# The last two chunks of a fused attention and FFN kernel: FFN and output projections placed in other gaps, the last one in parts of 256 columns

## What was changed

FFN and output projections of chunks 28 to 31 are placed otherwise between the scores and attention products of chunks 30 and 31, on TensorE, ScalarE and VectorE, with a new list of banks. The second half of the last output projection is made in two parts of 256 columns, in banks of their own, and VectorE multiplies and adds each part. On the SyncE queue the last transpose comes after a store and a load.

```diff
@@ bank_orders
-    for c in (NC - 2, NC - 1):
-        quarters(c, 0, 1)
-        lend((0, 1), two("F", c - 2))
-        quarters(c, 2, 3)
-        lend((0, 1), two("O", c - 2))
-    lend((0, 1, 2, 3, 4, 5, 0, 1), two("F", NC - 2, NC - 1) + two("O", NC - 2, NC - 1))
+    f, o = two("F", *range(NC - 4, NC)), two("O", *range(NC - 4, NC))
+    quarters(NC - 2, 0, 1)
+    lend((0, 1), f[:2])
+    quarters(NC - 2, 2, 3)
+    lend((2, 0, 1), f[2:3] + o[:2])
+    quarters(NC - 1, 0, 1)
+    lend((0, 1), f[3:5])
+    quarters(NC - 1, 2, 3)
+    lend((0, 1, 2, 3, 4, 5, 0, 1, 2, 3), o[2:4] + f[5:] + o[4:] + [("O", NC - 1, 2)])
@@ SyncE queue
-            ao_transpose(sync, NC - 1)
             store(sync, NC - 3)
             load_xr(sync, NC - 1)
+            ao_transpose(sync, NC - 1)
             store(sync, NC - 2)
...
-            sync.wait_ge(S["dve_last"], 1)
+            sync.wait_ge(S["dve_last"], 2)
@@ VectorE (chunks 30 and 31 written out; y = 30, z = 31)
+            attn_out(v, y, 0, step)
+            attn_out(v, y, 1, step)
+            masked(v, y, 2)
+            ffn_out(v, y - 1, 0)
+            masked(v, y, 3)
+            gate(v, y - 1, 0)
+            proj_out(v, y - 2, 0)
+            proj_out(v, y - 2, 1)
+            attn_out(v, y, 2, step)
+            attn_out(v, y, 3, step)
+            masked(v, z, 0)
+            masked(v, z, 1)
+            ffn_out(v, y - 1, 1)
+            gate(v, y - 1, 1)
+            ffn_out(v, y, 0)
+            gate(v, y, 0)
+            attn_out(v, z, 0, step)
+            attn_out(v, z, 1, step)
+            masked(v, z, 2)
+            masked(v, z, 3)
+            proj_out(v, y - 1, 0)
+            proj_out(v, y - 1, 1)
+            ffn_out(v, y, 1)
+            attn_out(v, z, 2, step)
+            attn_out(v, z, 3, step)
+            gate(v, y, 1)
+            ffn_out(v, z, 0)
+            gate(v, z, 0)
+            ffn_out(v, z, 1)
+            gate(v, z, 1)
+            proj_out(v, y, 0)
+            proj_out(v, y, 1)
+            proj_out(v, z, 0)
+            v.wait_ge(S["pool_add"], pair(y, 1))
+            landed(v, f"xr_in{z % XR}", z // XR)
+            for q in range(2):
+                n = slice(512 + q * 256, 768 + q * 256)
+                v.wait_ge(S["pe_o"], pair(z, 1) + q)
+                v.tensor_tensor(tb[:, n], banks[bank["O", z, 1 + q]][:, 0:256], gg[z % 2][:, n], ALU.mult).then_inc(S["dve_o"], 1)
+                v.wait_ge(S["dve_o"], pair(z, 1) + q)
+                v.tensor_tensor(xr[z % XR][:, n], tb[:, n], xr[z % XR][:, n], ALU.add).then_inc(S["dve_last"], 1)
@@ ScalarE
+            exponent(a, y, 0)
+            exponent(a, y, 1)
+            tanh(a, y - 2, 0)
+            tanh(a, y - 2, 1)
+            exponent(a, y, 2)
+            exponent(a, y, 3)
+            tanh(a, y - 1, 0)
+            exponent(a, z, 0)
+            exponent(a, z, 1)
+            tanh(a, y - 1, 1)
+            tanh(a, y, 0)
+            exponent(a, z, 2)
+            exponent(a, z, 3)
+            tanh(a, y, 1)
+            tanh(a, z, 0)
+            tanh(a, z, 1)
@@ TensorE
-            for c in (NC - 2, NC - 1):
-                scores(t, c, 0)
-                scores(t, c, 1)
-                attend(t, c - 1, 2)
-                attend(t, c - 1, 3)
-                ffn(t, c - 2, 0)
-                ffn(t, c - 2, 1)
-                scores(t, c, 2)
-                scores(t, c, 3)
-                attend(t, c, 0)
-                attend(t, c, 1)
-                o_project(t, c - 2, 0)
-                o_project(t, c - 2, 1)
-            attend(t, NC - 1, 2)
-            attend(t, NC - 1, 3)
...
+            scores(t, y, 2)
+            scores(t, y, 3)
+            attend(t, y, 0)
+            attend(t, y, 1)
+            ffn(t, y - 1, 0)
+            o_project(t, y - 2, 0)
+            o_project(t, y - 2, 1)
+            scores(t, z, 0)
+            scores(t, z, 1)
+            attend(t, y, 2)
+            attend(t, y, 3)
+            ffn(t, y - 1, 1)
+            ffn(t, y, 0)
+            scores(t, z, 2)
+            scores(t, z, 3)
+            attend(t, z, 0)
+            attend(t, z, 1)
+            o_project(t, y - 1, 0)
+            o_project(t, y - 1, 1)
+            ffn(t, y, 1)
+            attend(t, z, 2)
+            attend(t, z, 3)
+            ffn(t, z, 0)
+            ffn(t, z, 1)
+            o_project(t, y, 0)
+            o_project(t, y, 1)
+            o_project(t, z, 0)
+            for q in range(2):
+                bank_free(t, ("O", z, 1 + q))
+                p = banks[bank["O", z, 1 + q]][:, 0:256]
+                for kc in range(8):
+                    n = kc * 1024 + 512 + q * 256
+                    i = t.matmul(p, aot[z % 2][:, kc * 128:(kc + 1) * 128], wo[:, n:n + 256],
+                                 start=(kc == 0), stop=(kc == 7))
+                i.then_inc(S["pe_o"], 1)
```

More of the change, by code:

```diff
@@ L577, in vector_program @@
             proj_out(v, 2, 0)
-            for c in range(5, NC):
+            for c in range(5, NC - 2):
                 nxt = c < NC - 4
@@ L601, in vector_program @@
                     quantised(v, c + 4)
-            proj_out(v, NC - 3, 1)
-            attn_out(v, NC - 1, 2, step)
-            attn_out(v, NC - 1, 3, step)
-            for c in (NC - 2, NC - 1):
[L606 to L614, removed]
@@ L615, in vector_program @@
-            v.wait_ge(S["dve_o"], pair(c, 1))
-            r = xr[c % XR][:, 512:1024]
-            v.tensor_tensor(r, tt[1], r, ALU.add).then_inc(S["dve_last"], 1)
+            y, z = NC - 2, NC - 1
+            proj_out(v, y - 3, 1)
+            attn_out(v, y - 1, 2, step)
+            attn_out(v, y - 1, 3, step)
+            masked(v, y, 0)
+            masked(v, y, 1)
+            ffn_out(v, y - 2, 0)
+            gate(v, y - 2, 0)
+            ffn_out(v, y - 2, 1)
+            gate(v, y - 2, 1)
@@ L1164, in tensor_program @@
                 o_project(t, c - 2, 1)
-            for c in (NC - 2, NC - 1):
-                scores(t, c, 0)
-                scores(t, c, 1)
-                attend(t, c - 1, 2)
-                attend(t, c - 1, 3)
-                ffn(t, c - 2, 0)
-                ffn(t, c - 2, 1)
-                scores(t, c, 2)
-                scores(t, c, 3)
-                attend(t, c, 0)
-                attend(t, c, 1)
-                o_project(t, c - 2, 0)
-                o_project(t, c - 2, 1)
-            attend(t, NC - 1, 2)
-            attend(t, NC - 1, 3)
[L1180 to L1185, removed]
+            y, z = NC - 2, NC - 1
+            scores(t, y, 0)
+            scores(t, y, 1)
+            attend(t, y - 1, 2)
+            attend(t, y - 1, 3)
+            ffn(t, y - 2, 0)
+            ffn(t, y - 2, 1)
+            scores(t, y, 2)
[33 more added lines that the diff above has]
+                i.then_inc(S["pe_o"], 1)
         def inverse_std(p, c, n, step):
```

## The computation

```python
xn = layernorm(x)
q, k, v = xn @ Wq.T, xn @ Wk.T, xn @ Wv.T          # 16 heads of 64
s = sliding_window_attention(q, k, v, 128) @ Wo.T  # chunks of 128: previous + current chunk, banded
q_lhs, q_rhs = int8 codes of xn (scale by row) and of rhs (scale by column)
g = silu((q_lhs @ q_rhs) * lhs_scale * rhs_scale)
x = x + s * g
```

## The kernel as it stood

| what | value |
|---|---|
| time, median of 3 runs | 693.39 us (692.75 to 693.94) |
| the profiled execution's own time | 693.16 us |
| its span on the slowest core (core 5) | 691.6 us |
| spans of all cores | 687.3 to 691.6 us |
| TensorE busy | 653.8 us (95%) |
| VectorE, ScalarE, GpSimd busy | 459.2, 350.8, 170.3 us |
| granted TensorE clock, each core | 0.998 to 1.0 |
| DMA transpose of the attention output, last 90 us, issue to landing | 3.1 to 5.0 us |

### Profiler output for the unedited kernel

One profiled execution on the slowest core, in us unless ns is written; L12 is line 12 of the kernel. 1 busy time (PEld: TensorE's weight loads), 2 busy tenths in 40 slices (PEclk: granted clock), 3 DMA queues, 4 the chain that ended last, 5 costly groups with the idle time before them and its releaser, 6 DMA issues.

```text
span 691.6 us, 17027 instructions; the slowest of 8 cores (687.3 to 691.6 us)
## 1 busy us (share of the span) xinstructions
PE 653.8 (95%) x5756; PEld 417.3 (60%) x5756; DVE 459.2 (66%) x936; ACT 350.8 (51%) x475; POOL 170.3 (25%) x295
## 2 busy tenths in 40 slices
PE   1999878899999999999999999999999999999987
PEld 0784355566666666666666666666666666666543
DVE  3647455676777667777777677677776677754485
ACT  1433775545455555555555555554555555554441
POOL 4601481032221211222212221222212112211113
PEclk9999999999999999999999999999999999999999
DMA  8999167255443435454644545655446475643134
GB/s 186 145 195 273 65 104 186 49 137 139 123 98 93 116 123 138 138 137 124 108 97 105 130 129 137 138 138 123 96 106 107 123 138 138 108 124 61 52 120 137
DMA packets 108948, 86.21 MB, mean 125 GB/s; under 512 B 91072, under 2 KB 91328, under 8 KB 108864
## 3 DMA queue, kind: packets, MB, share of 16 engines
q1 hardware_dynamic: 103824, 76.56, 44.4%
q0 software_dynamic: 4608, 8.39, 7.8%
q10 hardware_dynamic: 432, 0.16, 0.1%
HBM read 54.69 MB, written 16.78 MB: 103 GB/s over the span
## 4 chain that ended last, share of the span: by engine, by line
PE 90%; issue 3%; DVE 2%; ACT 2%; DMA 1%; POOL 1%; DVEq 0%; ACTq 0%; POOLq 0%
PE pj L903 30%; PE pj L878 27%; PE psc L903 15%; PE psc L968 5%; PE psc L878 4%; PE pav L991 3%; PE pav L992 2%; PE pav L878 1%; PE psc L960 1%; DMA xs<-x 1%; DVE zz L421 1%; ACT ee L671 1%; PE psc L835 1%; ACT qrhs L642 0%; PE pav L903 0%
## 5 line engine op out<-in xcount | busy, mean ns | idle before, releaser
L1212 POOL TENSOR_TENSOR xr<-tt,xr 128x512 f32<-128x512 f32 x63 | 79.9, 1271 | 348.0 <-DVE tt L434 347.9
L671 ACT ACTIVATE ee<-psc 128x1024 bf16<-128x1024 f32 (+1 forms) x128 | 121.5, 999 | 51.6 <-PE psc L968 51.3
L878 PE MATMUL pj<-xnt,wk 128*128 128x256 bf16 x912 | 107.3, 273 | 1.4 <-DVE zz L421 1.4
L903 PE MATMUL pj<-wv,xnt 128*128 128x512 bf16 x440 | 104.8, 379 | 0.0
L878 PE MATMUL pj<-xnt,wq 128*128 128x256 bf16 x848 | 101.2, 274 | 0.0
L878 PEld LDWEIGHTS pj<-xnt,wk 128*128 128x128 bf16 x912 | 88.4, 98 | 18.1 <-issue 2.4
L878 PEld LDWEIGHTS pj<-xnt,wq 128*128 128x128 bf16 x848 | 82.7, 99 | 15.6
L402 DVE TENSOR_TENSOR ee<-ee,mask_s 128x1024 bf16<-128x1024 bf16 (+1 forms) x116 | 74.9, 684 | 0.1
L677 ACT ACTIVATE gg<-zz 128x512 f32<-128x512 f32 x64 | 40.4, 631 | 66.0 <-DVE zz L421 66.0
L903 PEld LDWEIGHTS pj<-wv,xnt 128*128 128x128 bf16 x440 | 42.9, 98 | 46.2
L903 PE MATMUL pj<-qrhs,qlt 128*128 128x512 bf16 x288 | 69.2, 386 | 0.4 <-DVE tt L434 0.4
(11 more groups left out here) (132 smaller groups left out, 853.8 us busy)
## 6 DMA issues: line engine op xcount, KB each, us to landing
xs<-x SPq DMA_DIRECT2D x32, 512.0 KB, 5.9
xr<-x SPq DMA_DIRECT2D x32, 512.0 KB, 5.3
y<-xr SPq DMA_DIRECT2D x31, 512.0 KB, 4.8
wq<-wqt POOLq DMA_DIRECT2D x8, 256.0 KB, 7.8
wk<-wkt POOLq DMA_DIRECT2D x8, 256.0 KB, 9.1
wv<-wvt POOLq DMA_DIRECT2D x8, 256.0 KB, 20.5
wo<-wot POOLq DMA_DIRECT2D x8, 256.0 KB, 7.3
gg<-rhst SPq DMA_DIRECT2D x3, 512.0 KB, 4.5
```

What stands on the lines that cost most here:

```text
L671: a.activation(o, i, AF.Exp, scale=0.125).then_inc(S["act_exp"], 1)
L878: i = t.matmul(p[:, m * 256:(m + 1) * 256], w[:, kc * 1024 + (2 * g + m) * 128:kc * 1024 + (2 * g + m + 1) * 128], xnt[s % 2][:, kc * 256: ...
L903: return t.matmul(p, src[:, off + kc * step:off + kc * step + 128], w[:, kc * 1024 + h * 512:kc * 1024 + (h + 1) * 512], start=(kc == 0), ...
L1212: p.tensor_tensor(r, tt[h], r, ALU.add).then_inc(S["pool_add"], 1)
```

## Timing with the edit

About level: a run takes 0.23% more time than it did.

The change makes the kernel slower by a little over 0.2%: 695.15 us (median of 13 runs) against 693.39 us, ratio 1.0023 with a 95% interval of 1.0015 to 1.0031, so 1.0 to 2.1 us. The ratio leaves out the three executions, two before and one after, in which one die ran at a lower granted clock and took over 730 us. The execution that was profiled took 693.69 us, with a span of 692.1 us on its slowest core (core 3); it is the fastest of the 13.

A forecast was written before the change was run, and what follows sets the result against it. After TensorE's net gain of 1.2 us, VectorE's chain, then GpSimd's two halves, were to bound the end. Last add 0.8 us earlier, half taken off for the late transpose: 693.4 - 0.4 = 693.0 us, range 691.5 to 694.6.

The forecast's parts named there:

- the deduction for the late transpose: On the SyncE queue: last transpose behind a store and a load may land late; half the 0.8 us gain taken off.
- strongest way to the other side: Last transpose lands near 685 us, final projection starts over 2 us late, bank wait not regained: 694.9 us (slower: 0.16).
- short last parts as a saving: At the kernel's end: 256-column parts shorten VectorE's last multiply and add from 0.69 us to about 0.42 us each.
- expected gain of 0.8 us: At the kernel's end: VectorE's last add ends at about 688.4 us against 689.19 us, 0.8 us earlier.
- TensorE's waits: After 656 us: projections fill some 3.9 us of lost TensorE time; a new bank 2 wait loses 2.7 us.
- VectorE's chain: Chunks 30 and 31: FFN evictions and gates run one behind the other, with tanh between; VectorE becomes the limit.
- forecast net gain of 1.2 us on TensorE: After 656 us: 3.9 us of lost TensorE time given back, less 2.7 us for the new bank wait.
- the limit that was forecast behind it: VectorE takes chunk 30's output projection near 683.3 us; GpSimd then needs 2.49 us for two halves before the last parts.

## Review

### Why the prediction was wrong

Forecast: 693.0 us (range 691.5 to 694.6), no change most likely. Measured: 695.15 us, slower by 1.0 to 2.1 us and 0.55 us above the range.

**The main cause: the last transpose stands behind a 512 KB store and a 512 KB load.** The change moves the transpose of chunk 31's attention output behind them in the SyncE queue, and the store in turn waits for GpSimd. In the changed kernel it was issued at 679.00 us, landed 4.71 us later, and TensorE stood 1.33 us before the last output projection; in the kernel before it landed in 3.1 us, 5.5 us before it was wanted. Two runs show that this is the loss. In both the transposes were replaced by copies of the same size, which left the kernel before at a ratio of 0.9998. The changed kernel was then slower than the kernel before by a ratio of 1.0019; with the last copy put back ahead of the store and the load, and nothing else, it was 0.9998, and VectorE's last add came 1.2 to 1.4 us earlier. With copies, this one line accounts for the loss; with the transposes themselves it was not run.

**The step that failed: the deduction for the late transpose.** The prediction expected VectorE's last add 0.8 us earlier and took half of that off again, 0.4 us, as the last transpose now queued behind a store and a load and might land late. With copies, the place in the queue cost 1.2 to 1.4 us. It read 3.1 us as the landing time of a transpose alone, but that was one with the same store and load issued right behind it. With them right ahead, the last transpose landed in 4.6 to 5.1 us on the eight cores of the changed kernel. In the kernel before, the transpose that took 5.0 us (issued at 614.00 us) had a 512 KB load 1.19 us ahead of it; another took 4.9 us (633.64 us) without one on its queue in the 10 us before, so these rows give a price but no rule. The prediction did name this case, as its strongest way to the other side, with 694.9 us, 0.25 us from what was measured. That closeness is partly luck: it had the transpose land near 685 us and the final projection over 2 us late, where the profiled core shows 683.7 us and 1.33 us.

**The second step that was off: short last parts as a saving.** The prediction took 0.42 us for each 256-column multiply and add. The multiplies took 0.41 us and the second add 0.43 us, but the first add took 1.31 us. Its two inputs lie in SBUF, as do those of GpSimd's residual of the first half, which ran from 687.25 to 688.51 us beside it. In the kernel before, the single add of 512 columns began at 688.50 us, just as that residual ended. With the last half in one piece the end came about 0.5 us earlier in the trace, at an equal wait for the copy; the measured time didn't resolve that. The Trainium skill, page "SBUF — State Buffer", section "Who interferes with whom", says that a VectorE instruction with two SBUF inputs contends with a GpSimd instruction that reads SBUF. The trace agrees: 1.31 us against 0.43 us, while a multiply with one operand in PSUM kept 0.69 us inside GpSimd's residual of 683.88 to 686.37 us in the kernel before:

```profile
684.26 0.69 DVE L434 TENSOR_TENSOR tt<-psc,gg 128x512 f32<-128x512 f32 x1 [0.58 <-PE psc L903]
```

So the expected gain of 0.8 us was too large as well. With the last copy first, but the parts of 256 columns kept, the last add came only 0.2 us earlier than in the kernel before.

**What was right: TensorE's waits and VectorE's chain.** The prediction said that TensorE would stand from 656.4 to 659.1 us, as the first FFN product of chunk 29 goes to PSUM bank 2, which holds scores that ScalarE has yet to read. The changed kernel shows 2.63 us there, ended by that exponential. The forecast net gain of 1.2 us on TensorE is there too, once the last copy comes first: its last product ends 1.13 us earlier than before. And the limit that was forecast behind it holds: VectorE took chunk 30's output projection 683.13 - 650.60 = 32.53 us after chunk 30's first scores (forecast 683.3 us, or 32.56 us), and GpSimd's two residuals then held back the last parts. Swapping two products, so that work covers the bank wait, left 0.92 us of it, and the time didn't move (1.0019 both). That was with the copy still late, so it shows that the bank wait isn't the loss, and not that it costs nothing otherwise.

**What the new order was worth.** With the last copy first, the half in one piece and the two products swapped, the kernel took 0.9983 of the time before (interval 0.9974 to 0.9992), and VectorE's last add came 0.8 us earlier, as much as the prediction had expected of the change before its deduction. The swap hardly moved that end: GpSimd's last residuals started 0.04 us earlier than without it. So projections between scores and attention products can pay, by about what was forecast; the transpose's place in the queue and the parts of 256 columns took that away and more.

**What stays open.** Behind chunk 30's first scores the real traces show +0.7 to +1.2 us on VectorE's last add, the times 1.0 to 2.1 us. The profiled execution was the fastest of 13, and others may have waited longer for the transpose: with copies, TensorE's wait for it varied from 1.45 to 2.49 us between cores. TensorE's low clock may have a share too. Where nothing else differed, a core that ran its products at 1.2 GHz behind a gap ended 1.4 to 1.7 us later. Behind the bank wait of 2.6 us this was seen on 11 of 32 cores in four profiles, and behind the shorter one of 0.92 us on none of 16. Behind the wait for the late transpose or copy it was seen in the last projection on 6 of 32 cores, and on none of the 16 with the copy first. But in the kernel before, with transposes and with copies, it came behind its own longest gap (1.64 us) on 6 of 16 cores, so it isn't shown that the change made it more frequent.

### What to carry to other kernels

Before a transfer is moved down a queue, take the landing time behind transfers like those that it will follow, and set it against the time at which its reader wants it; a doubt of that kind is to be worked out, not halved. Time won on the busiest engine reaches the end only as far as that engine still sets it: here TensorE won 1.1 us, and VectorE's chain, GpSimd's residuals or the transfer decided how much of it arrived. And before a last step is split to shorten it, look at what will run beside its first part: here that part met GpSimd's residual, and the split cost 0.5 us in the trace.

### What the runs showed of the hardware

- VectorE operations with both inputs in SBUF are held up by a GpSimd add that runs beside them: a 256-column f32 add 1.31 us instead of 0.43 us, a pair of 128x1024 bf16 mask multiplies 2.10 us instead of 1.28 us. The two rows below show the same pair at 2.09 us in the kernel before, where GpSimd's residual began ahead of it. So an earlier VectorE can lose its lead at once, as in the kernel with the two products swapped.

```profile
662.08 2.49 POOL L1212 TENSOR_TENSOR xr<-tt,xr 128x512 f32<-128x512 f32 x2 [8.93 <-DVE tt L434]
...
663.62 2.09 DVE L402 TENSOR_TENSOR ee<-ee,mask_s 128x1024 bf16<-128x1024 bf16 x2
```

- A DMA transpose of 256 KB in SBUF and a DMA copy of the same size in pieces of 256 bytes behave nearly alike here: 4.6 to 5.1 and 4.8 to 5.9 us with a 512 KB store and load issued right ahead, 3.1 and 2.9 us (3.8 us on one core) with them right behind, and the whole kernel has a ratio of 0.9998.
- TensorE's granted clock fell from 2.4 to 1.2 GHz behind a gap of 1.6 to 2.7 us on some cores and not on others of the same program in the same execution, and cost each of them 1.4 to 1.7 us where nothing else differed.
